# Four graph layers on one core: row halves of every sum side by side, block-diagonal weights, degrees by one product

## The edit

Every sum now has the two halves of a strip's 1024 rows on the two halves of the partitions. A shared unit issues, for each 128 rows of vectors and each of the two sweeps, two 64-column products side by side; the weights become block-diagonal 128 x 128 matrices, so that a post takes four products of 128 columns (eight in sweeps 1 and 2, where the turned vectors are a second term). The row sums of a strip are transposed in squares of 32 and reduced on VectorE, and one product at the end adds the squares up for all strips. The turns of sweep 1 stand in its first strip, and their copies stay in the buffer for partial sums. Folding and keeping of sums take one operation over 128 partitions each; in sweep 1 ScalarE copies the finished sum.

```diff
 def first_sweep(T, unit, post, turn):
     for j in range(T - 1, 0, -1):
         block("alone", 0, j)
+        turn(1, j)
+    block("own", 0, 0, (0,))
     turn(1, 0)
-    block("own", 0, 0)
+    block("own", 0, 0, (1, 2, 3))
...
-            if n == 0:
-                degrees(s - 1)
...
-        turn(1, s)
         block("own", s, s)
...
+                direct = square_slot(key) if only_squared(key) else slot
+                srcs = ((direct, square_slot(key)) if k == 3 else
+                        (square_slot(key), slot) if k == 6 else (direct, direct))
                 for b in range(2):
-                    both = vecs[:, col * NT + 2 * q + b].rearrange("p g d -> p (g d)")
...
-                            last = nc.tensor.matmul(to[:, i, :], both, src[:, b, cols], **flags)
+                    for g in range(2):
+                        first = opens and b == 0 and not (g == 0 and k == 1 and s == 1)
+                        for i in range(NI):
+                            last = nc.tensor.matmul(
+                                to[i * D:(i + 1) * D, g, :],
+                                vecs[:, col * NT + 2 * q + b, (k - 1 + g) % 2, :],
+                                srcs[g][:, b, i * BANK:(i + 1) * BANK], start=first,
+                                stop=closes and b == 1 and not (g == 0 and k == 1),
+                                skip_group_check=True)
...
-            def degrees(s):
-                pe.wait_ge(rows_folded, s + 1)
...
-                for t in range(NT):
-                    last = nc.tensor.matmul(turn_ps[:, t:t + 1], row_fold[:, t * P:(t + 1) * P],
-                                            ones[:, 0:1], start=True, stop=True)
+            def degrees():
+                pe.wait_ge(rows_parted, T + 2)
+                upto(turn_copied, 2 * T)
+                nc.tensor.matmul(turn_ps[:, 0:T * SW // SQUARE], same_row[:, :],
+                                 row_parts[:, 0:T, :].rearrange("p s c -> p (s c)"),
+                                 start=True, stop=True).then_inc(deg_done, 1)
...
-                for t in range(NT):
-                    last = nc.tensor.matmul(post_ps[:, t * D:(t + 1) * D],
-                                            src[rows, t * P:(t + 1) * P], w,
-                                            start=True, stop=True)
+                terms = [(src, weights[:, k - 1, :])]
+                if k in TURNED:
+                    turned_rows = partial[:, 0, s, :] if k == 1 else turned_sb[:, :]
+                    terms.append((turned_rows, weights[:, SWEEPS + k - 1, :]))
+                to = post_ps[:, :].rearrange("p (c t d) -> p t c d", c=2, d=D)
+                for t in range(NT // 2):
+                    for n, (rows, w) in enumerate(terms):
+                        last = nc.tensor.matmul(to[:, t], rows[:, t * P:(t + 1) * P], w,
+                                                start=n == 0, stop=n == len(terms) - 1,
+                                                skip_group_check=True)
...
             def fold(kind, k, s, u):
...
-                nc.vector.tensor_tensor(to[0], bank[half, :], own, ALU.add).then_inc(fold_split, 1)
-                nc.vector.tensor_copy(moved_sb[half, :], bank[other, :]).then_inc(fold_split, 1)
-                dve.wait_ge(fold_split, n_splits[0])
-                nc.vector.tensor_tensor(to[1], moved_sb[half, :], moved, ALU.add).then_inc(folded, 1)
+                dve.wait_ge(partial_kept, kept_before(k, s))
+                nc.vector.tensor_tensor(to, bank, to, ALU.add).then_inc(folded, 1)
...
             def fold_rows(s):
+                folded_rows = scratch[:, 0:2, :].rearrange("p c i -> p (c i)")
                 dve.wait_ge(rows_added, rows_total[s])
-                after(dve, deg_done, s)
                 nc.vector.tensor_tensor(row_fold[:, :], row_sums[:, 0], row_sums[:, 1],
                                         ALU.add).then_inc(rows_folded, 1)
+                dve.wait_ge(rows_folded, s + 1)
+                nc.vector.transpose(folded_rows, row_fold[:, :]).then_inc(rows_squared, 1)
+                dve.wait_ge(rows_squared, s + 1)
+                nc.vector.reduce_sum(row_parts[:, s, :],
+                                     folded_rows.rearrange("p (c j) -> p c j", j=SQUARE),
+                                     AX).then_inc(rows_parted, 1)
```

More of the change, by code:

```diff
@@ L26, with first_sweep @@
 RING = 8
+SQUARE = 32
 def strip_of(k, s, T):
     return s if k in (1, 3, 5) else (T - 1) - s
-def first_sweep(T, unit, post, turn, degrees):
+def first_sweep(T, unit, post, turn):
     def block(kind, s, u, units=range(NQ)):
@@ L49, in first_sweep @@
         if s == 1:
+            block("alone", 1, T - 1, (0,))
             post(1, 0)
+            block("alone", 1, T - 1, (1, 2, 3))
+            block("shared", 1, 0)
+            rights, lefts = rights[1:], []
+            block("diag", 0, 0)
         else:
@@ L58, in first_sweep, with between @@
                 block("alone", s, rights[n])
-            if n == 0:
-                degrees(s - 1)
-                if s - 1 in HELD:
-                    block("diag", s - 1, s - 1)
+            if n == 0 and s > 1 and s - 1 in HELD:
+                block("diag", s - 1, s - 1)
             if n < len(lefts):
                 block("shared", s, lefts[n])
-        turn(1, s)
         block("own", s, s)
 HELD = (0, 1, 2, 3, 7)
-def between(T, k, unit, post, turn, degrees):
+def between(T, k, unit, post, turn):
     def some(d, units):
@@ L264, in graph_layers @@
         x_shift = dinv
-        unused = partial
-        w_top = sb("w_top", [P, SWEEPS, D])
-        w_cat = sb("w_cat", [P, 3, D])
+        unused = partial[:, 1].rearrange("p s (t d) -> p (s t) d", d=D)
+        unused_2 = [row_sums[:, b].rearrange("p (t d) -> p t d", d=D) for b in range(2)]
+        unused_2 += [row_fold[:, :].rearrange("p (t d) -> p t d", d=D),
+                     sum_sb[:, :].rearrange("p (t d) -> p t d", d=D)]
+        unused_2 = [tiles[:, t, :] for tiles in unused_2 for t in range(tiles.shape[1])]
+        weights = sb("weights", [P, SWEEPS + 2, P])
         bias_sb = sb("bias_sb", [P, 3, D])
         ident = sb("ident", [P, P])
-        ones = sb("ones", [P, 2])
+        same_row = sb("same_row", [P, P])
         shared_ps = [ps(f"shared_ps{b}", [P, NI, BANK]) for b in range(2)]
@@ L394, in load_constants @@
                 act.dma_start(ident[:, :], eye).then_inc(w_loaded, 16)
[L395 to L398, removed]
+                act.dma_start(weights[:, :, :], wpairs).then_inc(w_loaded, 16)
+                act.dma_start(same_row[:, :], same).then_inc(w_loaded, 16)
                 act.dma_start(bias_sb[:, :, :], bias).then_inc(w_loaded, 16)
@@ L409, in add_up, with copy_turned @@
                     act.wait_ge(x_loaded[n], 16)
-                by_tile(n, ACT.Copy, x_summed, lambda t: unused[:, t * P:t * P + D],
-                        accum_out=x_sum)
+                by_tile(n, ACT.Copy, x_summed, lambda t: unused[:, t, :], accum_out=x_sum)
+            def copy_turned(k, s):
+                to = partial[:, 0, s, :] if k == 1 else turned_sb[:, :]
+                act.wait_ge(turned, turns_before(k, s) + 1)
+                if k == 2:
+                    after(act, post_done, strips_before(k, s))
+                nc.scalar.activation(to, turn_ps[:, :], ACT.Copy).then_inc(turn_copied, 1)
             add_up(1)
@@ L424, in _, with keep, take_sum @@
                     load_constants()
-            def copy_begun(s):
-                rows = partial[D:P, s * SW:(s + 1) * SW]
-                both = shared_ps[s % 2][:, :, :].rearrange("p b i -> p (b i)")
+                else:
+                    copy_turned(1, T + 1 - n)
+            def keep(s):
                 act.wait_ge(unit_done, block_done("shared", 1, s, s - 1))
[L430 to L442, removed]
+                nc.scalar.activation(partial[:, 1, s, :], shared_ps[s % 2][:, 1, :],
+                                     ACT.Copy).then_inc(partial_kept, 1)
+            def take_sum(s):
+                act.wait_ge(unit_done, block_done("own", 1, s, s))
+                after(act, post_done, s)
+                nc.scalar.activation(sum_sb[:, :], shared_ps[s % 2][:, 0, :],
+                                     ACT.Copy).then_inc(sum_copied, 1)
             def post(k, s):
@@ L458, in post @@
                             tanh_ready, 1)
+            copy_turned(1, 1)
+            copy_turned(1, 0)
             for s in range(T):
                 if s > 0:
-                    copy_begun(s)
-                copy_turned(1, s)
+                    keep(s)
+                take_sum(s)
                 post(1, s)
@@ L514, in shared @@
                     upto(folded, fold_no["diag", k - 1, T - 1, T - 1] + 1)
+                if opens and k == 1:
+                    upto(sum_copied, s - 1)
+                elif opens and (k, s) == (2, 1):
+                    upto(sum_copied, T)
                 vectors_of(k, col, q)
@@ L568, in unit @@
```

(96 more changed lines are left out.)

118 lines of the change are left out of this document (27 added, 91 removed).

## What the kernel has to compute

```python
# layer 0, twice:  x = tanh(concat([adj @ x, x], axis=1) @ W[k])
# layer 1:         F_CONST - B_CONST * x - R_CONST * sum(x * (adj @ x), axis=1, keepdims=True)
# layer 2, three times (w = adj * adj):  x = (w @ x) @ W.T + b
# layer 3:         a = adj + I;  deg = a.sum(axis=1);  dinv = where(deg > 0, deg ** -0.5, 0)
#                  out = (dinv[:, None] * a * dinv[None, :]) @ x @ W
h = jnp.maximum(_layernorm(x, axis=-1), 0.0)
x = x + layer(h, adj)          # for each layer in turn
```

## Baseline

| | |
|---|---|
| median of 3 runs | 3314.99 us (3314.59 to 3318.71) |
| profiled execution | 3314.81 us, span 3312.9 us, mean granted clock 0.996 |
| PE | busy 3254.8 us (98%) |
| PEld | busy 1321.1 us (40%) |
| VectorE (DVE) | busy 1124.4 us (34%) |
| ScalarE (ACT) | busy 1127.6 us (34%) |
| HBM read | 1156.02 MB, 350 GB/s over the span |
| chain that ended last | PE 91%, DMA 5%, DVE 2%, ACT 1% |

### One profiled run, no edit

The page is one execution under the profiler, slowest core; times in us unless marked ns, Lnnn a source line. Parts: engine busy times, 40 slices in busy tenths (PEclk is TensorE's granted clock), DMA queues, the critical chain, the costliest instruction groups (busy, mean ns, idle before and its releaser), DMA issues.

```text
span 3312.9 us, 29552 instructions
## 1 busy us (share of the span) xinstructions
PE 3254.8 (98%) x12048; PEld 1321.1 (40%) x12048; DVE 1124.4 (34%) x1676; ACT 1127.6 (34%) x903; POOL 29.3 (1%) x69
## 2 busy tenths in 40 slices
PE   6999999999999999999999999999999999999998
PEld 1333444444444443333344444444444433333333
DVE  2788877665311465221120000010000322221223
ACT  6000000000000005555565655665555633333310
POOL 0000000000000000000000000000000000000000
PEclk9999999999999999999999999999999999999999
DMA  9999988897888889988898988898888899999998
GB/s 399 411 397 388 384 359 346 311 372 293 321 328 322 295 328 361 331 327 323 298 391 348 345 323 300 321 364 342 323 320 301 340 369 396 397 401 403 399 387 347
DMA packets 161735, 1160.08 MB, mean 350 GB/s; under 512 B 19136, under 2 KB 19392, under 8 KB 20672
## 3 DMA queue, kind: packets, MB, share of 16 engines
q1 hardware_dynamic: 158544, 1153.77, 90.2%
q10 hardware_dynamic: 3056, 4.42, 0.4%
HBM read 1156.02 MB, written 2.10 MB: 350 GB/s over the span
## 4 chain that ended last, share of the span: by engine, by line
PE 91%; DMA 5%; DVE 2%; ACT 1%; issue 0%; ACTq 0%; SPq 0%; POOL 0%; DVEq 0%; POOLq 0%
PE shared_ps L536 46%; PE shared_ps L531 23%; PE sum_ps L554 17%; DMA ring<-adj_units 4%; PE post_ps L637 3%; PE shared_ps L554 1%; DVE row_sums L843 1%; DMA extra<-adj_units 1%; ACT partial L404 1%; PE turn_ps L611 0%; PE turn_ps L599 0%; DMA resid<-x_rows 0%; ACT vecs L404 0%; DVE sum_sb L821 0%; ACTq L399 0%
## 5 line engine op out<-in xcount | busy, mean ns | idle before, releaser
L475 ACT ACTIVATE extra<-ring 128x2048 f32<-128x2048 f32 x544 | 1031.0, 1909 | 923.0 <-PE shared_ps L536 360.6
L536 PE MATMUL shared_ps<-ring,vecs 128*128 128x512 f32 x1792 | 778.0, 594 | 1.2 <-DMA ring<-adj_units 1.2
L531 PE MATMUL shared_ps<-ring,vecs 128*64 128x512 f32 x1792 | 775.9, 592 | 0.6 <-ACT extra L475 0.6
L531 PE MATMUL shared_ps<-extra,vecs 128*64 128x512 f32 x1792 | 776.0, 592 | 0.0
L536 PE MATMUL shared_ps<-extra,vecs 128*128 128x512 f32 x1792 | 774.9, 593 | 0.0
L554 PE MATMUL sum_ps<-ring,vecs 128*64 128x512 f32 x2272 | 511.6, 602 | 36.0 <-ACT vecs L404 14.5
L843 DVE TENSOR_TENSOR row_sums<-row_sums,ring 128x2048 f32<-128x2048 f32 x220 | 504.2, 2292 | 25.1 <-DMA ring<-adj_units 2.2
L536 PEld LDWEIGHTS shared_ps<-ring,vecs 128*128 128x128 f32 x1792 | 337.6, 190 | 429.8 <-issue 428.3
L536 PEld LDWEIGHTS shared_ps<-extra,vecs 128*128 128x128 f32 x1792 | 338.7, 190 | 427.0 <-issue 425.9
L531 PEld LDWEIGHTS shared_ps<-ring,vecs 128*64 128x64 f32 x1792 | 244.3, 137 | 505.1 <-issue 504.2
L821 DVE TENSOR_TENSOR sum_sb<-shared_ps,partial 64x1024 f32<-64x1024 f32 x35 | 42.8, 1223 | 1135.0 <-PE shared_ps L536 853.3
(11 more groups left out here) (84 smaller groups left out, 910.0 us busy)
## 6 DMA issues: line engine op xcount, KB each, us to landing
ring<-adj_units SPq DMA_DIRECT2D x1080, 1024.0 KB, 7.2
extra<-adj_units SPq DMA_DIRECT2D x20, 1024.0 KB, 13.9
out_rows<-resid ACTq DMA_DIRECT2D x8, 256.0 KB, 7.1
resid<-x_rows ACTq DMA_DIRECT2D x1, 1536.0 KB, 10.8
resid<-x_rows SPq DMA_DIRECT2D x1, 256.0 KB, 4.5
resid<-x_rows ACTq DMA_DIRECT2D x1, 256.0 KB, 4.7
w_top<-w_right ACTq DMA_DIRECT2D x2, 112.0 KB, 27.6
w_cat<-w_concat ACTq DMA_DIRECT2D x1, 96.0 KB, 14.6
```

The costliest lines, as they stand in the source:

```text
L475: nc.scalar.activation(square_slot(key), slot, ACT.Square).then_inc(squared, 1)
L531: last = nc.tensor.matmul(to[g * D:(g + 1) * D, i, :], both[:, g * D:(g + 1) * D], src[:, b, cols], **flags)
L536: last = nc.tensor.matmul(to[:, i, :], both, src[:, b, cols], **flags)
```

## On the chip

New time over old: 0.9827, so faster.

The changed kernel takes 3258.99 us (median of 4 runs, 3256.21 to 3259.88) against 3315.06 us before: a ratio of 0.9827, 95% interval 0.981 to 0.9844, 56.1 us less. The profiled execution took 3259.55 us, its span is 3257.8 us, and the chain that ended last is PE 90%, DMA 6%, DVE 2%.

The account below looks back on a forecast made before the run. The prediction took TensorE to bound the kernel except at its DMA-bound ends. Gains of 22, 3, 11 (less one wide product) and 5 us, minus 3, made about 37 us less: 3278 us, range 3262 to 3304.

Parts of the forecast that it names:

- One 128-column product and two 64-column products side by side cost the same: In the shared units: 0.868 us for a full 128-column product, 0.866 for two 64-column products, so swapping is free.
- Products priced by busy time over count: On TensorE: costs taken as group time divided by count, such as 56.4 / 28 = 2.01 us for an eight-product post.
- A post of four products at 1.08 us: In posts of sweeps 3 to 5: four 128-column products replace eight at 2.01 us, saving 0.93 each, 22 over 24 posts.
- the 0.2 us more that was named: In posts of sweeps 1 and 2: two products of 128 columns make each some 0.2 us dearer, minus 3 us.
- The posts of sweeps 6 and 7 fall mostly in the DMA-bound end and give about 3 us: In the last sweeps: a quicker PE gains little at DMA share 0.99; about 3 us, with the shorter folds there.
- Degrees 11 us, less one wide product: Nine row-sum groups on PE cost 1.93 us each; three lie in the DMA-bound start, six give 11 us.
- Turns moved to the first strip give 5 us: In sweep 1: turns move to where PE waits for transfers; those of strips 3 to 7 give 5 us.
- The strongest way to a slower kernel: On 1792 full products of sweeps 1, 2, 4, 5: pairs at 0.901 us cost 61 us, giving about 3339; held unlikely.

## Review

### Why the prediction was too cautious

The prediction was a gain of 37 us, 3278 us in a range of 3262 to 3304; measured were 56.1 us, 3258.99. The direction and the main mechanism, fewer small products on TensorE, were right. The main cause is the form of TensorE's instructions: with both old forms put back, shared units in products of 128 columns and posts in eight products of 64 rows, the kernel took 3295.22 us, 36.2 us more than changed. The prediction had 25 us for these posts, 22 in sweeps 3 to 5 and 3 in the later ones, and nothing for the shared units. Two of its steps fell short there: the boundaries between forms had no term in its sum, and sweep 6 was taken for bound by transfers. A third, the turns, gave nothing where 5 us were counted. The degrees are worth 13.1 us more (3272.05 us with them put back). Added up, with the 0.2 us of the turns, this leaves 7 us of the 56.1.

- **One 128-column product and two 64-column products side by side cost the same: right by itself.** With full columns alone put back the kernel took 3261.52 us, 2.5 us more and within the intervals; long runs of shared units take 58.57 us before and 58.47 after.
- **Products priced by busy time over count: this step failed, as it leaves out boundaries between forms.** Such a price says nothing of what stands beside a product. Before, posts, shared units and single blocks (units that serve one sum) had three different forms. A single block beside wide products, those of 128 columns, took 7.02 us, beside pairs 6.87; a post of four products took 1.09 us among pairs and 0.89 among wide products. The loads of weights point to the reason: between products of one form the next weights are loaded 0.43 us ahead, and where the form changes their load begins only with the product. Before, a strip had boundaries both around its post and around its single block; after, only those around the post are left, and with the wide shared units alone put back only those around the single block. So putting the wide shared units back costs 2.5 us, eight products in the posts 26.3, and both, with the posts' half rows, 36.2. The half rows add nothing: eight products take 1.73 us without a boundary, and with boundaries 1.93 over 128 rows and 1.92 over 64. In sweep 4, 458.10 us before and 449.43 after, 2 us of the 8.7 come from boundaries and 6.7 from the posts' own time.
- **A post of four products at 1.08 us: right.** It was 1.09 us, and posts of sweeps 1 and 2, eight products of 128 columns, were 1.98 us; before they were 1.73 to 1.93, so the 0.2 us more that was named is near. The price of a post follows its number of products. Between column pairs, eight products cost 1.88 us with a single column (a degree group), 1.93 with 64 columns and 1.98 with 128. The Trainium skill, "TensorEngine Tiling (Array Packing)", Instruction Overhead, says that a matmul of 1 column takes as long as one of 60; these traces agree in kind and stay nearly flat up to 128 columns for float32 products with weights of their own. The loads of these weights are busy for 1.86 us in a group of eight with 1 or 64 columns and for 0.97 in a post of four, so the price may be that of the loads; no run separates the two.
- **The posts of sweeps 6 and 7 fall mostly in the DMA-bound end and give about 3 us: this step failed.** The part from sweep 6 on gained 10.5 us. With eight products a post put back, each post of sweep 6 cost 0.84 us more, as in sweep 4, and this last part 7.6 us. The prediction took a DMA share of 0.99 for the limit, though the same row had PE busy for 149.85 of 150 us: both were near their limit, the transfers could still run faster (402 GB/s before, 406 after), and PE set the pace. Only behind it, in sweep 7, where PE's rows show waits for the ring, was the saving given back: 10.47 us from post to post before, 10.51 after.
- **Degrees 11 us, less one wide product: undersized by 2 to 3.** With them put back the kernel took 13.1 us more; some 3 us of their 16 was absorbed in the start.
- **Turns moved to the first strip give 5 us, since PE waits for transfers there: this step failed.** With the turns put back into their strips the kernel took 3258.79 us, no difference. In the first strip PE does wait for transfers, but the first turn also waited for all constants, weights and biases included, 15.0 us; that made the first post 4.0 us later, which the prediction had at nothing. The 5 us for the strips themselves were right: with a first turn that waits for the identity alone the first post came 3.9 us sooner, and sweep 2 began 4.8 us sooner than with the turns in their strips. Of this 4.8 us, 2.9 show in the times (3255.86 against 3258.79 us).
- **The strongest way to a slower kernel, pairs at 0.901 us each, did not happen:** that figure held waits for transfers, as the prediction said.

What stays open are the last 7 us, taken as a difference of medians and on the assumption that the parts add up. The traces place some of it. In sweep 6 a post no longer waits for VectorE's sum, which takes 0.68 us over 128 partitions and took 1.23 over 64: against the kernel with both old forms but the new VectorE operations, that is 0.2 us in each of five strips and 1.9 in the last, 3 us in all. The prediction counted these shorter operations only within its 3 us for the end. Some of the rest lies in sweep 1, where the order of units in the second strip changed as well, and in the tail behind the last product. None of these was put back alone.

### What to carry to other kernels

Before a stage is called DMA-bound, look for waits of the compute engine in it: here a DMA share of 0.99 beside an engine that hardly ever waited still passed on what that engine saved. Price TensorE's small products by their number and by the form of their neighbours, from one start to the next in the timeline, and not by mean durations. When work is moved into idle time, check what it has to wait for there, as the 15.0 us of the first turn show.

### What was not expected of the hardware

Undoing one form change did nothing and undoing two cost 36.2 us, because the cost of a boundary belongs to the pair of forms that meet at it: 0.15 us after a single block and 0.2 us around a post, where the first weights are not loaded ahead. And eight float32 products between column pairs cost 1.88, 1.93 and 1.98 us with 1, 64 and 128 columns.
